# Two copies change their places in ScalarE's order of the first attention

## The chip, the cores and the metric

The program runs on one core of a Trainium2 chip. The metric is the device time of one execution in microseconds (us). A core has five engines with an instruction stream each: TensorE (PE in the profile, with its weight loads shown apart as PEld), VectorE (DVE), ScalarE (ACT), GpSimd (POOL) and SyncE (SP), which here only issues transfers. An engine takes its own stream in the written order; between engines, semaphores decide who may go on.

## The reference, cut to what matters

The whole reference has four layers with a layer norm behind each: an attention with rotary positions, a mixture of experts, a linear attention and a dequantised feed-forward part. The change lies in the first one:

```python
Q = split_heads(x @ wq.T)      # x is (16, 256, 128): 16 heads of 8
K = split_heads(x @ wk.T)
V = split_heads(x @ wv.T)
Q = _rope(Q)
K = _rope(K)
scores = jnp.einsum('bhqd,bhkd->bhqk', Q, K) / dk ** 0.5
scores = jnp.where(causal, scores, -jnp.inf)
probs = jax.nn.softmax(scores, axis=-1)
out = jnp.einsum('bhqk,bhkd->bhqd', probs, V)
...
x = _layernorm(x + out @ wo.T, axis=-1)
```

## The kernel before

The first attention goes through 16 sequences of 256 tokens, one step for each sequence, b. Every engine has a function `step(b)` in which the work of several sequences is interleaved by hand: the scores of sequence b, the row maxima of sequence b+2, the projections of sequence b+4 (called n), the values of sequence b+3 (called values), and the end of sequences b-1 (prev) and b-2 (prev2). The steps go from b = -4, where only the work ahead is valid, to b = 15; the work ahead ends with b = 11 (n) and b = 12 (values).

A step has 12 units, two for each of six pairs p. A unit is one PSUM bank of 128x512 scores. For each pair TensorE makes the scores (`score_pair`, L714, banks 0 and 1), ScalarE takes their exponentials (`exponentials`, L1749) and GpSimd puts zeros above the diagonal (`select`, L1989). The scores of the next pair wait until both exponentials of this one are done. Beside it TensorE makes the pair of scores from which the maxima of b+2 are taken (`max_pair`, L688 and L693, banks 2 and 3), and VectorE reduces both banks (`take_max`, L1233); the next `max_pair` waits for both reductions.

Three chains run through the step besides.

- The query and key of sequence n: TensorE projects them behind pair 1, VectorE multiplies by the rotary table (`rotate`, L1220), GpSimd adds (`add_turned`, L1969), and then the sum is split into three bf16 parts: ScalarE rounds it (`first_part`, L1763), GpSimd takes the remainder (L1974), ScalarE rounds that (`second_part`, L1773), GpSimd takes the third part (`third_part`, L1979). SP then writes the parts to a scratch in HBM (L564) and reads them back in the order of the stacked operand (L573). SP's queue also carries the maxima through a scratch (write L552, read L557), and the scores of the next sequence wait for that read.
- The values: `project_values` (L665) writes bank 6 in pair 2, `copy_values` on ScalarE (L1755) moves them to SBUF, and that frees bank 6. `transpose_values(prev, 1)` on TensorE (L757, in pair 3) writes the same bank and waits for it.
- The normalised tokens: VectorE normalises sequence b-2 (`apply_norm`, L1289, in pair 2), TensorE transposes it into bank 7 (`transpose_norm`, L798, in pair 4), and `copy_tokens` on ScalarE (L1785) moves it to SBUF, which frees bank 7. `transpose_att(prev)` on TensorE (L780, in pair 5) writes bank 7 and waits for that. Behind it in TensorE's stream stand half of the weighted values (`weigh_values(now, 1)`, L734 and L739), the output projection (L786) and the scores of the next sequence.

At the end of VectorE's step stands `split_max` (a CAST at L1241 and three small operations behind it), which splits the finished maxima of b+2. ScalarE's step ends with the issue of the loads of the later stage (`load_later`).

Steps 2 to 9 run in a loop of four on all engines but GpSimd, whose steps are all written out.

Of the kernel before, what the change touches and what calls it, by code (L numbers as in the profile page):

```python
# [105 lines left out]
def wait(eng, sem, value):  # L106

    if not isinstance(value, int) or value > 0:
        eng.wait_ge(sem, value)
# [67 lines left out]
def build(nc, t):  # L177
    ctx = ExitStack()
    with ctx:
# [1527 lines left out]
        def _(act):  # L1707
# [23 lines left out]
            def load_later(b):  # L1731

                if b.fixed():
                    if b.index() == -1:
                        act.dma_start(b1[:, :, :], t["b1"]).then_inc(w1_in, 16)
                    if b.index() in LATER:
                        load_expert(LATER[b.index()])
                elif b.rem % 2 == 0:
                    load_expert(b.quad * 2 - (1 if b.rem == 0 else 0))
                if b.valid():  # L1740
                    load_rows(b)

            def exponentials(b, i):
                g, u = paired(i)
                act.wait_ge(sc_ready, b.count(UNITS, i + 1))
                if u == 0:

                    wait(act, av_ready, b.count(4, g - 3))
                nc.scalar.activation(ET[:, 3 * g + u, :], bank[i % 2][:, :], ACT.Exp, scale=DK0 ** -0.5).then_inc(exp_done, 1)  # L1749

            def copy_values(b):
                act.wait_ge(vp_done, b.count(1, 1))

                wait(act, av_ready, b.count(4, -12))
                nc.scalar.activation(V0[:, b.rem, :, :, 0:DK0],  # L1755
                                     bank[6][:, 0:TPB * D].rearrange("p (t h d) -> p t h d", t=TPB, d=DK0),
                                     ACT.Copy).then_inc(v_copied, 1)

            def first_part(b):
                act.wait_ge(rope_step, b.count(1, 1))  # L1760

                wait(act, scr_out, b.count(16, 0))
                nc.scalar.activation(part(0), qk[:, :, :], ACT.Copy).then_inc(part1, 1)  # L1763

            def copy_av(b, a):
                act.wait_ge(av_ready, b.count(4, 2 * a + 2))

                wait(act, avT_ready, b.count(2, a - 1))
                nc.scalar.activation(av0[:, a], bank[4 + a][:, :], ACT.Copy).then_inc(av_copied, 1)

            def second_part(b):
                act.wait_ge(part_step, b.count(3, 1))
                nc.scalar.activation(part(1), rem1[:, :, :], ACT.Copy).then_inc(part_step, 1)  # L1773

            def copy_att(b):
                act.wait_ge(attT_ready, b.count(1, 1))

                wait(act, wo_ready, b.count(1, 0))
                nc.scalar.activation(attT0[:, :], bank[7][:, 0:S], ACT.Copy).then_inc(attT_copied, 1)

            def copy_tokens(b):
                act.wait_ge(xT_ready, b.count(1, 1))
                at = b.count(S)
                x = XT[:, at:at + S] if b.fixed() else XT[:, bass.ds(at, S)]
                nc.scalar.activation(x, bank[7][:, 0:S], ACT.Copy).then_inc(xT_copied, 1)  # L1785

            def copy_max(b):
                act.wait_ge(nmt_ready, b.count(1, 1))

                wait(act, max_out, b.count(16, -16))  # L1790
                nc.scalar.activation(nmt[:, b.rem % 2, :], bank[6][:, 0:S // 2].bitcast(BF16), ACT.Copy).then_inc(nmt_copied, 1)

            def step(b):
                nxt, prev, prev2 = b.plus(1), b.plus(-1), b.plus(-2)
                values, n = b.plus(AHEAD - 1), b.plus(AHEAD)
                for i in range(UNITS):
                    if b.valid():
                        exponentials(b, i)
                    if i == 1 and nxt.valid():
                        copy_max(nxt)  # L1800
                    if i == 2 and prev.valid():
                        copy_av(prev, 1)
                    if i == 5 and n.valid():
                        first_part(n)
                    if i == 6 and values.valid():
                        copy_values(values)
                    if i == 8 and n.valid():
                        second_part(n)
                    if i == 10 and prev2.valid():
                        copy_tokens(prev2)  # L1810
                if prev.valid():
                    copy_att(prev)
                if b.valid():
                    copy_av(b, 0)
                load_later(b)

            act.wait_ge(consts, 1)
            over_heads(act, step)

# [463 lines left out]
```

## Time and profile before

| | us |
|---|---|
| median of 3 runs | 1162.72 |
| the three runs | 1162.72, 1157.67, 1163.87 |
| the profiled execution, its own time | 1159.59 |
| its span, from the first to the last instruction | 1157.8 |
| first attention in the profiled execution, about | 0 to 311 |

The profiled execution is one of its own; 1.8 us of its time lie outside of the span. Starts in the rows are us from the span's start. A row of a timeline gives start, duration, engine, line, operation, output and input tiles with shapes, the count, and in brackets how long the engine had been idle and whom it waited for.

### The profile page before, as it was taken

How to read it: one execution, taken by the hardware profiler on the slowest of the kernel's cores; microseconds unless marked ns; L12 is line 12 of the kernel's file. 1: busy time of each engine (PE TensorE's matmuls, PEld its weight loads, DVE VectorE, ACT ScalarE, POOL GpSimd, SP SyncE). 2: the span in 40 equal slices, each digit the busy share in tenths (PEclk: the TensorE clock that was granted, in tenths of full speed). 3: DMA queues.
4: the chain of work that ended last, by engine and by line, in shares of the span. 5: the costliest groups of instructions: out<-in, count | busy, mean ns of one | idle time of the engine just before them, and what ended most of it. 6: DMA issues, size and time to landing. Idle time of an engine off the chain costs nothing.

```text
span 1157.8 us, 26839 instructions
## 1 busy us (share of the span) xinstructions
PE 1063.0 (92%) x9568; PEld 794.1 (69%) x9568; DVE 703.2 (61%) x1726; ACT 432.6 (37%) x919; POOL 438.3 (38%) x705
## 2 busy tenths in 40 slices
PE   2789999988799999999899999999999999998996
PEld 1355555545588888888766777767777777775775
DVE  2778888872374444444355666656666676657753
ACT  1256666665431332232443332312322232320364
POOL 4266676744362344532422222222222122201364
PEclk7799999997698999999899999999999999999998
DMA  4545555533301121112200000000000000000001
GB/s 104 105 112 120 117 110 120 118 92 87 96 1 53 51 54 53 51 53 45 96 13 10 10 10 11 11 12 10 8 7 10 10 11 10 10 2 1 1 29 46
DMA packets 60019, 54.20 MB, mean 47 GB/s; under 512 B 8495, under 2 KB 51887, under 8 KB 59895
## 3 DMA queue, kind: packets, MB, share of 16 engines
q1 hardware_dynamic: 45034, 36.85, 13.4%
q0 software_dynamic: 4320, 8.86, 3.1%
q10 hardware_dynamic: 10544, 6.84, 2.1%
q8 instruction: 81, 1.33, 0.5%
q14 instruction: 40, 0.33, 0.1%
HBM read 36.96 MB, written 15.56 MB: 45 GB/s over the span
## 4 chain that ended last, share of the span: by engine, by line
PE 81%; DMA 5%; DVE 4%; ACT 3%; issue 3%; POOL 3%; SPq 1%; ACTq 0%; DVEq 0%; POOLq 0%
PE bank L1032 10%; PE bank L1054 9%; PE bank L1077 8%; PE bank L968 6%; PE bank L1104 5%; PE bank L1039 5%; PE bank L1082 4%; PE bank L945 4%; PE bank L910 3%; PE bank L955 3%; PE bank L734 3%; PE bank L1151 2%; PE bank L895 2%; PE bank L1161 2%; PE bank L943 2%
## 5 line engine op out<-in xcount | busy, mean ns | idle before, releaser
L1538 DVE TENSOR_TENSOR ET<-bank,dtab 128x512 f32<-128x512 f32 x192 | 128.3, 684 | 94.4 <-PE bank L1054 93.9
L1233 DVE TENSOR_REDUCE nm<-bank 128x2 f32<-128x512 f32 (+1 forms) x192 | 122.8, 684 | 47.0 <-PE bank L693 45.3
L1749 ACT ACTIVATE ET<-bank 128x512 f32<-128x512 f32 x192 | 110.1, 596 | 76.0 <-PE bank L714 69.4
L1032 PE MATMUL bank<-xt,wqkv 128*128 128x256 f32 x768 | 123.7, 304 | 11.5 <-POOL xt L2155 5.2
L1032 PEld LDWEIGHTS bank<-xt,wqkv 128*128 128x128 f32 x768 | 102.2, 197 | 36.2 <-issue 19.1
L1989 POOL TENSOR_SCALAR_AFFINE_SELECT ET<-ET 128x256 f32<-128x256 f32 (+1 forms) x192 | 90.8, 483 | 79.1 <-ACT ET L1749 76.9
L1885 ACT ACTIVATE arenaB<-bank 128x512 f32<-128x512 f32 x62 | 37.1, 598 | 223.5 <-PE bank L1082 164.0
L1054 PE MATMUL bank<-arenaA 64*128 64x128 f32 (+1 forms) x1024 | 112.2, 349 | 5.7 <-DVE ET L1538 5.7
L2092 POOL DMA_INDIRECT spare<-x,idx x71 | 67.4, 949 | 114.5 <-PE bank L933 93.5
L1077 PE MATMUL bank<-ET,arenaC 128*64 128x256 f32 (+1 forms) x1024 | 98.6, 335 | 0.0
L1896 ACT ACTIVATE arenaA<-bank,bq 128x256 f32<-128x256 f32 x128 | 60.9, 476 | 98.0 <-PE bank L1032 98.0
L1054 PEld LDWEIGHTS bank<-arenaA 64*128 64x128 f32 x1024 | 76.3, 188 | 28.9 <-issue 13.4
L1077 PEld LDWEIGHTS bank<-ET,arenaC 128*64 128x64 f32 x1024 | 64.1, 138 | 29.1 <-issue 3.0
L968 PE MATMUL bank<-w,arenaB 128*128 x568 | 78.8, 282 | 0.0
L1448 DVE CAST xsT<-bank 128x128 fp32r<-128x128 f32 x71 | 20.7, 292 | 93.2 <-PE bank L933 93.2
L968 PEld LDWEIGHTS bank<-w,arenaB 128*128 128x128 f32 x568 | 69.0, 192 | 0.8
L2123 POOL DMA_INDIRECT lead<-y,idxs x64 | 62.1, 971 | 17.3 <-issue 17.3
L1855 ACT ACTIVATE spare<-bank 128x128 f32<-128x128 f32 x71 | 19.7, 278 | 127.3 <-PE bank L968 127.3
L2129 POOL TENSOR_TENSOR veps<-mv,epsc 128x2 f32<-128x2 f32 x16 | 3.0, 190 | 157.9 <-DVE mv L1492 157.9
L1039 PE MATMUL bank<-wqkv,xt 128*128 128x512 f32 x192 | 61.3, 428 | 0.2
L1896 ACT ACTIVATE arenaA<-bank,bk 128x256 f32<-128x256 f32 x128 | 61.1, 477 | 0.0
L1104 PE MATMUL bank<-wo,arenaB 128*128 128x128 f32 x512 | 59.9, 275 | 0.0
(222 smaller groups left out, 2114.8 us busy)
## 6 DMA issues: line engine op xcount, KB each, us to landing
scr<-arenaC SPq DMA_DIRECT2D x16, 384.0 KB, 3.0
arenaA<-scr SPq DMA_DIRECT2D x32, 192.0 KB
y<-spare SPq DMA_DIRECT2D x71, 64.0 KB
arenaA<-scr SPq DMA_DIRECT2D x32, 128.0 KB
w<-in_w ACTq DMA_DIRECT2D x16, 256.0 KB, 3.2
arenaC<-in_xT SPq DMA_DIRECT2D x16, 128.0 KB, 2.9
arenaA<-scr SPq DMA_DIRECT2D x32, 64.0 KB
X<-in_x ACTq DMA_DIRECT2D x16, 128.0 KB, 4.1
```

The costliest lines, as they stand in the source:

```text
L968: last = nc.tensor.matmul(out, hidT[:, k % 2, c * P:(c + 1) * P], w2[:, bass.ds(e, 1), c, :].rearrange("p o d -> p (o d)"), start=False, s ...
L1032: last = nc.tensor.matmul(ps[:, k * S:(k + 1) * S], wqkv[v][:, k, j * P:(j + 1) * P], x[:, u, :], start=(n == 0), stop=(n == 2))
L1039: last = nc.tensor.matmul(ps[:, :], x[:, u, i * P:(i + 1) * P], wqkv[v][:, 2, half * 512:(half + 1) * 512], start=(n == 0), stop=(n == 2))
L1054: last = nc.tensor.matmul(bank[2 + odd][:, n * n_q:(n + 1) * n_q], QK[rows, b.rem % 2, 1, pair, k0:k0 + P], QK[rows, b.rem % 2, 0, pair, k ...
L1077: last = nc.tensor.matmul(bank[4][rows, (r // 2) * S + k * P:(r // 2 + 1) * S], Vc[:, b.rem % 2, k, h, :], w, start=(k == 0 and r < 2), st ...
L1104: last = nc.tensor.matmul(bank[6][:, i * D:(i + 1) * D], attT[:, c, i * P:(i + 1) * P], wo[:, c, :], start=(c == 0), stop=(c == 7), skip_g ...
L1233: nc.vector.tensor_reduce(out, bank[max_bank(b, i // 2) + i % 2][:, :].rearrange("p (h k) -> p h k", k=keys), axis=AX.X, op=ALU.max, negat ...
L1538: nc.vector.tensor_tensor(ET3[:, j, :].rearrange("p (h q) -> p h q", h=shape[1]), bank[2 + j % 2][:, :].rearrange("p (h q) -> p h q", h=sh ...
L1749: nc.scalar.activation(ET[:, 3 * g + u, :], bank[i % 2][:, :], ACT.Exp, scale=DK0 ** -0.5).then_inc(exp_done, 1)
L1896: nc.scalar.activation(QK[:, nxt.rem % 2, k, j, :], bank[j % 2][:, k * S:(k + 1) * S], ACT.Relu, bias=bias[:, j:j + 1]).then_inc(relu_done, 1)
L1989: nc.gpsimd.affine_select(out=e, in_=e, compare_op=ALU.is_ge, fill=zero, base=0, pattern=[[0, n], [1, P]], channel_multiplier=-1).then_inc ...
L2092: nc.gpsimd.indirect_dma_start(xs[:, k % 4, :], None, x1[:, :], bass.IndirectOffsetOnAxis(ap=idx[:, k:k + 1], axis=0)).then_inc(xs_in[k % ...
```

## The change

On ScalarE, `copy_values` goes from behind the seventh exponential (unit 6) to behind the sixth (unit 5), and `first_part` from behind the sixth to behind the seventh. So the two change places around exponential 6. `copy_tokens` goes from behind the eleventh exponential (unit 10) to behind the tenth (unit 9). No instruction is added or removed, and no other engine's stream changes. The same function serves all steps, those ahead of sequence 0 too, in which there are no exponentials.

```diff
@@ def step(b) of ScalarE
                     if i == 2 and prev.valid():
                         copy_av(prev, 1)
-                    if i == 5 and n.valid():
+                    if i == 5 and values.valid():
+                        copy_values(values)
+                    if i == 6 and n.valid():
                         first_part(n)
-                    if i == 6 and values.valid():
-                        copy_values(values)
                     if i == 8 and n.valid():
                         second_part(n)
-                    if i == 10 and prev2.valid():
+                    if i == 9 and prev2.valid():
                         copy_tokens(prev2)
```

## Rows read from the trace of the kernel before

**Rows 1.** Section 1 of the page: busy time, share and instructions of each engine.
```profile
PE 1063.0 (92%) x9568; PEld 794.1 (69%) x9568; DVE 703.2 (61%) x1726; ACT 432.6 (37%) x919; POOL 438.3 (38%) x705
```

**Rows 2.** Stretches: length, busy time of each engine (instructions), granted clock, DMA share, GB/s.
```profile
268.00:278.00 10.00, 8.43 (x64) 4.16 (x64) 1.15 (x5) 4.85 (x10) 4.32 (x9) 0.50 0.46 137
...
285.00:302.00 17.00, 15.46 (x116) 10.66 (x113) 2.80 (x12) 4.88 (x10) 5.76 (x13) 0.50 0.03 9
```

**Rows 3.** Chain that ended last, step 7: start, us, engine, output, line.
```profile
171.95 0.39 ACT XT L1785
```

**Rows 4.** Timeline of all engines in step 6, from exponential 4 on.
```profile
150.17 1.09 ACT L1749 ACTIVATE ET<-bank 128x512 f32<-128x512 f32 x2 [1.44 <-PE bank L714]
...
150.52 0.61 PE L665 MATMUL bank<-lead,arenaC 128*128 128x128 f32 x4
...
151.50 0.39 PE L714 MATMUL bank<-arenaA 51*128 51x256 bf16 x4
...
151.84 1.22 POOL L1989 TENSOR_SCALAR_AFFINE_SELECT ET<-ET 128x512 f32<-128x512 f32 x2
...
152.00 0.63 ACT L1763 ACTIVATE arenaC<-arenaC 128x512 bf16<-128x512 f32 x1 [0.75 <-POOL arenaC L1969]
...
152.54 0.58 ACT L1749 ACTIVATE ET<-bank 128x512 f32<-128x512 f32 x1
153.02 0.38 ACT L1755 ACTIVATE arenaB<-bank 128x256 f32<-128x256 f32 x1
153.03 1.16 POOL L1974 TENSOR_TENSOR arenaC<-arenaC 128x512 f32<-128x512 f32 x1
153.06 1.28 DVE L1233 TENSOR_REDUCE nm<-bank 128x4 f32<-128x512 f32 x2
153.28 0.60 ACT L1749 ACTIVATE ET<-bank 128x512 f32<-128x512 f32 x1
...
153.45 0.66 PE L757 MATMUL bank<-identf,arenaB 128*128 128x128 f32 x4 [0.56 <-ACT arenaB L1755]
...
155.04 1.29 DVE L1233 TENSOR_REDUCE nm<-bank 128x2 f32<-128x512 f32 x2
155.06 0.41 PE L798 MATMUL bank<-identf,xn 128*128 128x128 f32 x2
...
155.47 0.59 ACT L1749 ACTIVATE ET<-bank 128x512 f32<-128x512 f32 x1
...
156.50 1.15 POOL L1979 TENSOR_TENSOR arenaC<-arenaC 128x512 bf16<-128x512 f32 x1
...
157.12 0.38 ACT L1785 ACTIVATE XT<-bank 128x256 f32 x1
...
157.61 1.22 POOL L1989 TENSOR_SCALAR_AFFINE_SELECT ET<-ET 128x512 f32<-128x512 f32 x2
...
157.64 0.41 PE L780 MATMUL bank<-identf,arenaB 128*128 128x128 f32 x2 [0.51 <-ACT XT L1785]
...
158.39 0.48 DVE L1241 CAST nmp<-nm 128x32 bf16<-128x32 f32 x1
```

**Rows 5.** VectorE's timeline: the reductions of pair 1 in steps 3 and 11.
```profile
103.06 1.29 DVE L1233 TENSOR_REDUCE nm<-bank 128x2 f32<-128x512 f32 x2 [0.79 <-PE bank L693]
...
222.27 1.29 DVE L1233 TENSOR_REDUCE nm<-bank 128x2 f32<-128x512 f32 x2 [0.79 <-PE bank L693]
```

**Rows 6.** Line L1241 as a group: ns min/median/max, first and last start.
```profile
L1241 DVE CAST nmp<-nm x16: 181/488/564, 38.7 to 261.5; 128x32 bf16<-128x32 f32 x16
```

**Rows 7.** TensorE's timeline: first scores of steps 2 and 13.
```profile
84.62 0.39 PE L714 MATMUL bank<-arenaA 51*128 51x256 bf16 x4 [1.12 <-DMA arenaA<-maxscr]
...
248.48 0.39 PE L714 MATMUL bank<-arenaA 51*128 51x256 bf16 x4 [0.89 <-DMA arenaA<-maxscr]
```

**Rows 8.** TensorE's timeline: the transposes of L780 in steps 13 and 14.
```profile
260.65 0.41 PE L780 MATMUL bank<-identf,arenaB 128*128 128x128 f32 x2 [0.45 <-ACT XT L1785]
...
274.43 0.66 PE L780 MATMUL bank<-identf,arenaB 128*128 128x128 f32 x2 [1.05 <-ACT XT L1785]
```

## The prediction

> **What bounds the kernel now.** I began with the busy times. TensorE is busy for 92% of the span and ScalarE for 37% [rows 1], so what ScalarE does costs nothing by itself: the change can act only through what waits for the three moved instructions. The second view was the chain that ended last, read in one full step of the first attention. There the reader sees ScalarE's copy of the tokens on the chain [rows 3]. The third view is the timeline of one whole step, 6, and it carries the working [rows 4].
>
> In that step ScalarE has exponentials 4 and 5 done at 150.17 + 1.09 = 151.26. It then stands for 0.75 us, because `first_part` waits for GpSimd's sum, and starts it at 152.00. Exponential 6 and the copy of the values stand behind it, though both had their data: the scores of pair 3 end at 151.50 + 0.39 = 151.89, the projected values at 150.52 + 0.61 = 151.13. TensorE is idle for 0.56 us ahead of L757 until the copy is through. Later in the step it is idle for 0.51 us ahead of L780, until the copy of the tokens is through, although these tokens were transposed by 155.06 + 0.41 = 155.47, and ScalarE had exponential 9 behind it at 155.47 + 0.59 = 156.06.
>
> So TensorE loses 1.07 us of a step of some 14.9 us to the two copies. But it is not alone at the bound. VectorE reduces the two banks of a pair, TensorE may refill them only then, and VectorE gets the next pair 0.70 us after it gave the last one back (153.06 + 1.28 = 154.34 to 155.04 [rows 4]). Three of the five handovers have no other cover than the small operations of a normalisation, or none. TensorE arriving earlier does not shorten these 0.70 us. VectorE's own loop has two places where it can gain. The first is the handover from pair 0 to pair 1: nine times, from step 3 to step 11, VectorE was idle there, for 0.79 us in the first and in the last of them [rows 5], against a least of 0.70. The second is the CAST that opens `split_max`. Its line takes 181 to 564 ns, with 488 as median, for one and the same shape [rows 6]. In step 6 it runs from 158.39 to 158.87, and GpSimd's selections 10 and 11 end at 157.61 + 1.22 = 158.83 [rows 4]: it ends when GpSimd ends.
>
> **The change part by part.** No instruction is added, removed or changed; the prices are those of shifts.
>
> Values first. After exponential 5 (151.26) the copy finds its values there (151.13), takes its 0.38 us and is gone by about 151.6. L757 then loses its wait of 0.56 us. Exponential 6 no longer stands behind `first_part`. A handover takes about 0.05 us (the copy's end at 153.40, L757 at 153.45), so it starts near 151.93 instead of 152.54 and ends at 152.51. Instructions on ScalarE overlap by about 0.10 us (152.54 + 0.58 against 153.02), so `first_part` runs from 152.41 to 153.04, 0.41 us later than before, and exponential 7 starts at 152.94 instead of 153.28: 0.34 us earlier.
>
> What the later `first_part` delays: GpSimd's remainder, which started at 153.03, directly behind the selections that end at 153.06. It now starts at about 153.09. That is 0.06 us late, and `second_part`, which needs its end (about 154.25), stands behind exponential 8 and does not come before 154.5. This is the cover; without it the delay would be the whole 0.41 us. The scores of pair 4, exponentials 8 and 9, selection 9 and `third_part` all come about 0.35 us earlier, so `third_part` ends at 157.30 instead of 157.65.
>
> Tokens. Behind exponential 9, which then ends near 155.7, the transposed tokens (155.47) are there, or come within 0.1 us while ScalarE has nothing else to do: exponential 10 needs scores that come behind the weighted values, near 156.6. Exponential 11 no longer has the copy ahead of it and comes about 0.3 us earlier, and L780 loses its 0.51 us.
>
> What that gives the loop of VectorE. Selections 10 and 11 stand on GpSimd behind `third_part`, at 157.61 in place and 0.35 us earlier with it; they end near 158.48. The CAST then needs only its least of 0.18 us instead of 0.49: 0.31 us for each step. That the CAST hangs on GpSimd is read from one coincidence of ends; if its length has another reason this term is 0, and its upper bound by the longest of the line is 0.564 - 0.181 = 0.38. I take 0.31. The Trainium skill speaks to this: SBUF — State Buffer, Who interferes with whom, says that a VectorE cast in its two-port mode and a GpSimd instruction exclude each other for a whole instruction, whoever came first. By that rule the term is 0.31 us for each step; without it, and with other reasons for the long CAST, it is 0.
>
> The sum in us, for the profiled execution:
>
> - Steps 2 to 11, nine full rounds of the loop: 9 x 0.31 = 2.8 for the CAST and 9 x (0.79 - 0.70) = 0.8 for the handover of pair 1. Bounds: 0 and 9 x (0.38 + 0.09) = 4.2.
> - Two places where a step's first scores wait for SP's chain of scratch transfers, 1.12 us in step 2 and 0.89 us in step 13 [rows 7]. The chain starts at `third_part` of steps 0 and 11, and in steady steps it is hidden. 2 x 0.35 = 0.7. Bounds: 0, and 1.12 + 0.89 = 2.0.
> - Steps 13, 14 and 15, in which VectorE has little or nothing to reduce and TensorE's wait for the tokens is a pure loss: 0.45 and 1.05 [rows 8], and 1.05 once more in step 15, as in 14. 2.55. Bounds: 0.45 for step 13 alone, and 2.55.
> - The steps before sequence 0 have no exponentials. There `first_part` waits for GpSimd whatever stands ahead of it, and nothing waits for the values so early: 0.
>
> Together 2.8 + 0.8 + 0.7 + 2.55 = 6.85, say 6.8 us. The profiled execution took 1159.59, its span plus 1.8. That lies 3.1 below the median; the mean of the four executions is 1161.0, and I count from it: 1161.0 - 6.8 = 1154.2, say **1154**.
>
> **The rivals.**
>
> *The gain of the steady steps is hidden.* The CAST keeps its length, or SP's chain or another handover holds the step. For it: a short copy whose length moves with a neighbour is thin evidence. Against it: the ends agree to 0.04 us. Left are 0.7 + 2.55 = 3.3 us: 1157.7.
>
> *The chain at its word.* TensorE's 0.56 and 0.51 us come off every step. For it: a copy lies on the chain [rows 3]. Against it: VectorE's handover of 0.70 us, which no TensorE can shorten. 9 x 1.07 + 0.7 + 2.55 = 12.9: 1148.1.
>
> *The clock.* TensorE was granted half clock (1.2 of 2.4 GHz) from 268 to 278 and from 285 to 302, with 8.43 and 15.46 us of TensorE work in them [rows 2]; ahead of the first stretch it had waited repeatedly for exponentials. With fewer waits it may keep its full clock in the first. The same transposes take 0.41 us at full clock and 0.66 at half [rows 8], so the work shrinks by 38%: 8.43 x 0.38 = 3.2 us more, 1151.0; with both stretches 9.1 more, 1145.1. Against it: steps 14 and 15 keep their other waits for exponentials. TensorE: Matmul & The Clock Gate, Part 1, in the Trainium skill says that the grant follows how busy TensorE has lately been; by that rule the time would be one of these two.
>
> *Slower.* `first_part` is now behind exponential 6, and the rounding chain becomes the pace. It decides when exponential 6 starts more than about 0.3 us after 151.93, for then the remainder ends too late for `second_part`. Then `third_part` comes up to one exponential, 0.58 - 0.10 = 0.48 us, later than before instead of earlier. The CAST waits longer by as much, 9 x 0.48 = 4.3, and SP's chain starts later twice, 1.0. Against 2.55 for the tokens that is 2.7 us: 1163.7. For it: the cover of the remainder is exact to 0.06 us. Against it: the scores of exponential 6 end at 151.89, long before.
>
> **How the numbers follow.** Chances: the forecast 0.46, its own range 1152 to 1157.5; the hidden gain 0.25; the chain at its word 0.07; the clock 0.13; slower 0.09. The range runs from 1147.5 to 1162.5: it holds the forecast, the hidden gain, the chain at its word and the clock's first stretch; outside are the second stretch (about 0.06) and most of the slower case, with what the runs before scatter by themselves. A measurement of this kernel can tell about 0.5% from no change, 5.8 us. Faster by more: the upper part of the forecast (0.30 of 0.46), the chain and the clock, 0.50. Within: the rest of the forecast, the hidden gain and most of the slower case, 0.45. Slower by more: 0.05.
>
> **What the profile of the changed kernel would show.** Right: no idle time of L757 for L1755 and of L780 for L1785; L1763 without a wait for GpSimd, or with a far shorter one; the CAST near 0.2 us in steps 3 to 11; steps of about 14.5 us; `third_part` 0.35 us earlier against the reductions of pair 3; the first scores of steps 2 and 13 earlier by some 0.4 and some 4.3 us. Wrong: a CAST that stays near 0.5; steps of 14.8 us with a new wait of L714 for the scratch; a remainder on GpSimd that starts behind an idle time for L1763; half clock in other stretches than 268 to 278 and 285 to 302.

## The result and the profile after

The changed kernel takes 1151.16 us (median of 11 runs, 1148.36 to 1156.35) against 1160.11 us for the kernel before (11 runs beside it, 1152.96 to 1164.37). The ratio of the runs is 0.9917, with a 95% interval of 0.9899 to 0.9936: 9.6 us less, with an interval of 7.4 to 11.7 (the two medians lie 9.0 us apart). Forecast were 1154, inside a range of 1147.5 to 1162.5; the forecast's own range began at 1152. The profiled execution has a span of 1148.3 us against 1157.8.

The busy times of the changed kernel (answer to [rows 1]) hardly move. VectorE has 2.4 us less to do although not one of its instructions was touched; its first CASTs, below, are 3.6 us shorter together (7.1 before, 3.5 after, the 16 of L1241).

```profile
PE 1055.7 (92%) x9545; PEld 791.0 (69%) x9568; DVE 700.8 (61%) x1726; ACT 432.0 (38%) x919; POOL 439.8 (38%) x705
```

Two groups of instructions, L757 and L780 of TensorE; under each stands all the idle time of TensorE ahead of it (us, times):

```profile
L757 PE MATMUL bank<-identf,arenaB x128: 272/273/474, 76.2 to 293.9; 128*128 128x128 f32 x128
...
  issue: 0.8, 3
L780 PE MATMUL bank<-identf,arenaB x32: 272/273/477, 81.9 to 295.0; 128*128 128x128 f32 x32
...
  issue: 0.4, 2
```

Neither waits for ScalarE any more. Before, L757 had waited 14.5 us for the copy of the values (19 times) and L780 7.7 us for the copy of the tokens (14 times), in the same view. The group of `first_part`, ScalarE's L1763, and that of VectorE's first CAST (answer to [rows 6]):

```profile
L1763 ACT ACTIVATE arenaC<-arenaC x16: 621/622/629, 11.7 to 223.4; 128x512 bf16<-128x512 f32 x16
...
  POOL arenaC L1969: 11.6, 3
```

```profile
L1241 DVE CAST nmp<-nm x16: 181/182/404, 39.2 to 257.1; 128x32 bf16<-128x32 f32 x16
```

`first_part` had waited for GpSimd's sum 15 times, 39.4 us in all; 3 times are left. The CAST has 182 ns as its median where it had 488; over steps 3 to 11 alone it is 181 where it was 499.

The timeline of step 6, to be laid beside [rows 4]:

```profile
150.03 0.38 ACT L1755 ACTIVATE arenaB<-bank 128x256 f32<-128x256 f32 x1
...
150.62 1.23 POOL L1989 TENSOR_SCALAR_AFFINE_SELECT ET<-ET 128x512 f32<-128x512 f32 x2
...
150.78 0.60 ACT L1749 ACTIVATE ET<-bank 128x512 f32<-128x512 f32 x1 [0.37 <-PE bank L714]
...
151.27 0.62 ACT L1763 ACTIVATE arenaC<-arenaC 128x512 bf16<-128x512 f32 x1
...
151.51 0.60 PE L757 MATMUL bank<-identf,arenaB 128*128 128x128 f32 x4
...
151.85 1.28 DVE L1233 TENSOR_REDUCE nm<-bank 128x4 f32<-128x512 f32 x2
151.98 1.16 POOL L1974 TENSOR_TENSOR arenaC<-arenaC 128x512 f32<-128x512 f32 x1
...
152.44 0.39 PE L714 MATMUL bank<-arenaA 51*128 51x256 bf16 x4 [0.33 <-ACT ET L1749]
...
153.18 0.39 PE L688 MATMUL bank<-arenaA 48*128 48x256 bf16 x4 [0.35 <-DVE nm L1233]
...
154.40 0.38 ACT L1785 ACTIVATE XT<-bank 128x256 f32 x1
...
154.91 1.16 POOL L1979 TENSOR_TENSOR arenaC<-arenaC 128x512 bf16<-128x512 f32 x1
...
155.76 0.38 PE L780 MATMUL bank<-identf,arenaB 128*128 128x128 f32 x2
155.85 1.29 DVE L1233 TENSOR_REDUCE nm<-bank 128x2 f32<-128x512 f32 x2 [0.24 <-PE bank L693]
...
156.08 1.23 POOL L1989 TENSOR_SCALAR_AFFINE_SELECT ET<-ET 128x512 f32<-128x512 f32 x2
...
157.17 0.18 DVE L1241 CAST nmp<-nm 128x32 bf16<-128x32 f32 x1
```

ScalarE copies the values at 150.03, right after exponentials 4 and 5, and has exponential 6 running before `first_part` at 151.27. L757 starts at 151.51 without an idle time. The tokens are copied at 154.40, in the gap behind exponential 9, and L780 starts at 155.76 without one. GpSimd's last two selections end at 156.08 + 1.23 = 157.31, and VectorE is done with its last reductions only at 155.85 + 1.29 = 157.14, so the CAST meets only the end of a selection and takes 0.18 us, its least. TensorE has waits in their place: 0.33 us for exponential 7 (L714) and 0.35 us for VectorE's maxima (L688), 0.68 us in this step where the two copies had cost 1.07.

The reductions of pair 1 in steps 3 and 11 (answer to [rows 5]), and TensorE's first scores of steps 2 and 13 (answer to [rows 7]):

```profile
102.58 1.29 DVE L1233 TENSOR_REDUCE nm<-bank 128x2 f32<-128x512 f32 x2 [1.09 <-PE bank L693]
...
218.96 1.29 DVE L1233 TENSOR_REDUCE nm<-bank 128x2 f32<-128x512 f32 x2 [0.70 <-PE bank L693]
```

```profile
84.13 0.39 PE L714 MATMUL bank<-arenaA 51*128 51x256 bf16 x4 [0.46 <-DMA arenaA<-maxscr]
...
244.12 0.39 PE L714 MATMUL bank<-arenaA 51*128 51x256 bf16 x4 [1.08 <-DMA arenaA<-maxscr]
```

In the changed kernel the wait ahead of pair 1 is 0.70 us in seven of the nine steps from 3 to 11, and 1.09 and 1.13 in steps 3 and 6.

Eight rounds of the loop took 222.27 - 103.06 = 119.21 us [rows 5], 14.90 each; now 218.96 - 102.58 = 116.38, 14.55 each. The 9.5 us of the span lie as follows: 0.48 ahead of step 3; 2.83 in these eight rounds; 1.05 from there to the first scores of step 13 (26.21 us before, 25.16 now); 4.18 from these to the end of the first attention's last work on TensorE, L809 (248.48 to 311.07 before, 244.12 to 302.53 now); 0.96 in all that follows.

In the steady steps TensorE has its full clock in both kernels; the same window before and after (length, busy time and instructions of PE, PEld, DVE, ACT, POOL, granted clock, DMA share, GB/s):

```profile
102.00:234.00 132.00, 121.97 (x1506) 73.15 (x1494) 117.08 (x264) 87.71 (x179) 92.27 (x166) 1.00 0.54 118
```

```profile
102.00:234.00 132.00, 123.46 (x1538) 74.24 (x1534) 116.83 (x272) 89.59 (x183) 94.53 (x170) 1.00 0.56 123
```

In the last part of the attention the half clock has moved. Windows of the changed kernel over it (answer to [rows 2]; columns as above):

```profile
265.00:268.00 3.00, 2.79 (x28) 1.26 (x30) 0.24 (x1) 1.51 (x4) 1.66 (x5) 0.55 0.27 52
268.00:276.00 8.00, 7.23 (x96) 5.02 (x91) 1.82 (x8) 4.95 (x10) 3.72 (x8) 0.93 0.68 203
276.00:291.00 15.00, 15.00 (x116) 11.30 (x118) 2.32 (x10) 5.17 (x11) 4.50 (x10) 0.56 0.04 12
...
296.00:302.60 6.60, 3.64 (x15) 3.14 (x16) 1.86 (x9) 3.43 (x7) 1.69 (x4) 0.50 0.24 76
```

From 268 to 276 TensorE has its full clock for most of the time (0.93); from 265 to 268, from 276 to 291 and at the end it has half or nearly half (0.55, 0.56, 0.50).

### The profile page after: what moved, and what is told of

Its sections match the earlier page's. It is cut to its first block, busy times and chain, and to the rows that moved or that the text cites. A ratio compares the mean times of both kernels' runs of the same rounds, so it can differ in the third digit from the quotient of the medians.

```text
span 1148.3 us, 26816 instructions
## 1 busy us (share of the span) xinstructions
PE 1055.7 (92%) x9545; PEld 791.0 (69%) x9568; DVE 700.8 (61%) x1726; ACT 432.0 (38%) x919; POOL 439.8 (38%) x705
## 3 DMA queue, kind: packets, MB, share of 16 engines
q8 instruction: 81, 1.33, 0.5%
## 4 chain that ended last, share of the span: by engine, by line
PE 68%; DVE 2%; POOL 1%; issue 1%; ACT 1%; DMA 1%; SPq 0%; ACTq 0%; DVEq 0%; POOLq 0%
PE bank L1032 9%; PE bank L1054 9%; PE bank L1077 8%; PE bank L968 6%; PE bank L1104 5%; PE bank L945 5%; PE bank L1039 5%; PE bank L1082 4%; PE bank L955 3%; PE bank L1151 2%; PE bank L1161 2%; PE bank L910 2%; PE bank L895 2%; PE bank L1096 1%; PE bank L943 1%
## 5 line engine op out<-in xcount | busy, mean ns | idle before, releaser
L1032 PE MATMUL bank<-xt,wqkv 128*128 128x256 f32 x768 | 120.8, 298 | 11.5 <-POOL xt L2155 5.2
L1032 PEld LDWEIGHTS bank<-xt,wqkv 128*128 128x128 f32 x768 | 99.2, 192 | 36.0 <-issue 18.4
```

The source lines that it names most:

```text
L1032: last = nc.tensor.matmul(ps[:, k * S:(k + 1) * S], wqkv[v][:, k, j * P:(j + 1) * P], x[:, u, :], start=(n == 0), stop=(n == 2))
```

## The experiments

All ratios are to the kernel before, from runs beside it on the same chip. The edits are shown shortened, a condition and its call on one line. The table gives, for the profiled execution of each, where the reductions of pair 1 start in step 3 and in step 11, one round worked out from it (the difference over 8), and the median length of VectorE's first CAST in steps 3 to 11.

| kernel | pair 1, steps 3 and 11 | a round, us | CAST, ns | ratio, 95% interval |
|---|---|---|---|---|
| before | 103.06, 222.27 | 14.90 | 499 | 1 |
| changed | 102.58, 218.96 | 14.55 | 181 | 0.9917 [0.9899, 0.9936] |
| values alone | 102.57, 222.70 | 15.02 | 277 | 1.0009 [0.9991, 1.0028] |
| tokens alone | 102.26, 220.85 | 14.82 | 504 | 0.9972 [0.9951, 0.9992] |
| tokens in the last steps | 103.84, 223.19 | 14.92 | 503 | 0.9981 [0.9956, 1.0006] |
| before, CAST as reduction | 102.64, 222.08 | 14.93 | 186 | 1.0000 [0.9980, 1.0021] |
| changed, GpSimd work late | 101.47, 219.61 | 14.77 | 450 | 0.9947 [0.9931, 0.9964] |
| changed, GpSimd work early | 102.62, 219.16 | 14.57 | 181 | 0.9915 [0.9893, 0.9937] |
| changed but for the last steps | 101.87, 217.91 | 14.51 | 181 | 0.9948 [0.9925, 0.9970] |
| changed, norm in another form | 100.71, 217.66 | 14.62 | 181 | 0.9915 [0.9891, 0.9939] |
| before, norm in another form | 104.98, 225.10 | 15.02 | 385 | 1.0013 [0.9993, 1.0033] |
| changed, norm earlier | 102.16, 219.90 | 14.72 | 439 | 0.9940 [0.9912, 0.9969] |
| the same, CAST as reduction | 101.76, 218.52 | 14.60 | 187 | 0.9932 [0.9905, 0.9958] |

The theory under test was that of the prediction: two loops nearly tied, TensorE's over ScalarE's copies and VectorE's own. The rivals were the chain at its word (every wait of TensorE that goes is time won), and the clock.

**The values alone.**

```
-  if i == 5 and n.valid(): first_part(n)
-  if i == 6 and values.valid(): copy_values(values)
+  if i == 5 and values.valid(): copy_values(values)
+  if i == 6 and n.valid(): first_part(n)
```

> The kernel before with the exchange of the value copy and the first rounding alone; the token copy stays behind the eleventh exponential. Two-loop theory (VectorE's loop holds the steady steps): the idle time of L757 for L1755 goes, that of L780 for L1785 stays near 0.5 us in steady steps and 1.05 in steps 14 and 15; the third part comes 0.35 us earlier; the CAST of L1241 falls only partly, to about 0.3 us, since exponential 11 still stands behind the token copy; 9 x 0.19 + 9 x 0.09 + 0.7 = 3.2 us faster in all. Chain at its word (all of TensorE's idle time comes off): 9 x 0.56 + 0.7 = 5.7 us. Clock theory (the gain arises in the last steps): 1 us or less.

Measured: 1160.41 us, 1.0009. It gave nothing, where the theory of two loops wanted 3.2 us and the chain 5.7; only the clock, with at most 1, is left by this run, and the shorter rounds of the kernels below speak against it. The CAST did become shorter (277 ns) and L757 lost its wait, and a round stayed at 14.90 (seven of the eight; one is 15.83 long, with 0.94 us of waiting for an exponential ahead of its scores). The timeline of step 6 of this kernel shows what took the CAST's gain:

```profile
157.62 0.38 ACT L1785 ACTIVATE XT<-bank 128x256 f32 x1
157.79 1.40 POOL L1989 TENSOR_SCALAR_AFFINE_SELECT ET<-ET 128x512 f32<-128x512 f32 x2
...
158.14 0.41 PE L780 MATMUL bank<-identf,arenaB 128*128 128x128 f32 x2 [0.51 <-ACT XT L1785]
...
158.89 0.34 DVE L1241 CAST nmp<-nm 128x32 bf16<-128x32 f32 x1
...
159.27 0.71 PE L786 MATMUL bank<-lead,arenaB 128*128 128x128 f32 x4
...
160.13 0.43 DVE L1269 TENSOR_TENSOR yres<-bank,X 128x256 f32<-128x256 f32 x1 [0.24 <-PE bank L786]
```

TensorE still waits 0.51 us for the tokens ahead of L780. Behind L780 stands the projection L786, and VectorE's next work after the split, the residual L1269, needs its result: it waits 0.24 us, which the kernel before did not have there. In steps 3 to 11 together it waits 8 times, 2.0 us. What VectorE saves at the CAST, it spends waiting for TensorE.

**The tokens alone.**

```
-  if i == 10 and prev2.valid(): copy_tokens(prev2)
+  if i == 9 and prev2.valid(): copy_tokens(prev2)
```

> The kernel before with the token copy behind the tenth exponential alone. Two-loop theory: the idle time of L780 for L1785 goes everywhere; the CAST keeps its length of about 0.49 us, since selections 10 and 11 stand behind a third part that is no earlier; the handover of pair 1 falls to 0.70: 9 x 0.09 + 2.55 = 3.4 us faster. Chain at its word: 9 x 0.51 + 2.55 = 7.1 us. Clock theory: 4.5 us or more, of it less than 1 before step 13.

Measured: 1157.72 us, 0.9972, 3.2 us less. A round has 14.82 us, about the 0.09 of pair 1's handover less (0.70 us from step 4 on). Step 6:

```profile
156.58 1.22 POOL L1989 TENSOR_SCALAR_AFFINE_SELECT ET<-ET 128x512 f32<-128x512 f32 x2
...
157.04 0.71 PE L786 MATMUL bank<-lead,arenaB 128*128 128x128 f32 x4
...
157.35 0.49 DVE L1241 CAST nmp<-nm 128x32 bf16<-128x32 f32 x1
...
158.62 0.42 DVE L1269 TENSOR_TENSOR yres<-bank,X 128x256 f32<-128x256 f32 x1
```

This is the mirror image. The projection is early (its end at 157.75 is 0.87 us ahead of L1269), L1269 does not wait for it, and now the CAST holds: it ends at 157.84, 0.04 us after GpSimd's selections at 156.58 + 1.22 = 157.80.

**The tokens in the last three steps alone.**

```
+  last = b.fixed() and b.index() >= 13
-  if i == 10 and prev2.valid(): copy_tokens(prev2)
+  if i == (9 if last else 10) and prev2.valid(): copy_tokens(prev2)
```

> The kernel before with the token copy behind the tenth exponential in steps 13, 14 and 15 alone. All theories: nothing moves before step 13 (first scores at 248.5). Two-loop theory: 2.55 us faster, all of it after 260. Clock theory: 4.5 us or more, with half clock in other or shorter stretches between 262 and 311 than before.

Measured: 1157.48 us, 0.9981, 2.2 us less with an interval of -5.1 to +0.7. It fits the 2.55 us of these steps; the interval excludes neither nothing nor the 4.5 of the clock theory.

**The kernel before with the CAST as a reduction.** VectorE's term by itself, with no ScalarE instruction moved:

```
-  nc.vector.tensor_copy(nmp[:, :, 0, :], nm[:, :, :])
+  nc.vector.tensor_reduce(nmp[:, :, 0, :], nm[...] as (t, h, 1), axis=AX.X, op=ALU.max)
```

> The kernel before, with the first cast of the split written as a reduction over one element, the form that ran at 0.68 us beside GpSimd in every step. It should take some 0.2 us in place of 0.48 and so give VectorE the 0.3 us of the prediction's main term, with nothing else touched. If TensorE's waits for the two ScalarE copies hold the step of 14.85 us by themselves, as the swap alone (1.001) and the pair (0.992) suggest, nothing comes of it: 0.999 to 1.001. If the two loops simply add, nine steps of 0.3 us: 0.9977.

Measured: 1160.96 us, 1.0000. Step 6:

```profile
157.41 1.22 POOL L1990 TENSOR_SCALAR_AFFINE_SELECT ET<-ET 128x512 f32<-128x512 f32 x2
157.44 0.41 PE L780 MATMUL bank<-identf,arenaB 128*128 128x128 f32 x2 [0.51 <-ACT XT L1786]
...
158.19 0.19 DVE L1241 TENSOR_REDUCE nmp<-nm 128x32 bf16<-128x32 f32 x1
...
158.57 0.71 PE L786 MATMUL bank<-lead,arenaB 128*128 128x128 f32 x4
...
159.43 0.42 DVE L1270 TENSOR_TENSOR yres<-bank,X 128x256 f32<-128x256 f32 x1 [0.32 <-PE bank L786]
```

The operation takes 0.19 us while GpSimd's selections run on to 158.63, so the 0.3 us are won in full. They are lost 1.2 us later, to L1270's wait of 0.32 us for L786 (8 times, 2.1 us in steps 3 to 11). This is the cleanest answer to the prediction's main term: the CAST's 0.31 us are worth nothing (the interval allows 2.3 us of the 2.8 at most) while TensorE waits for the tokens.

**The changed kernel with more work on GpSimd,** the same 0.40 us copy, once behind `third_part` ahead of the last selections, once ahead of the sum of the turned halves, where GpSimd waits some 1.0 us:

```
+  nc.gpsimd.tensor_copy(scratch, minus_half)    # 128x256
```

> The changed kernel with one more copy of 128x256 on GpSimd behind each third part, so ahead of selections 10 and 11; its result is not used. Two-loop theory: the copy takes about 0.4 us, selections 10 and 11 end later by as much, the CAST of L1241 is longer by the same 0.4 us, and each of nine steady steps is longer by that: 9 x 0.4 = 3.6 us slower than the changed kernel, a ratio to the kernel before near 0.995. If the CAST's length has another reason than GpSimd, or if the steps are held elsewhere: the CAST stays at 0.18 us, and the time stays that of the changed kernel, a ratio of 0.992.

> The changed kernel with the same extra GpSimd copy as in e5, put ahead of the sum of the turned halves, where GpSimd waits some 1.0 us in every step and VectorE is not held by it. If e5 lost its time because GpSimd's late selections hold the shared port in front of VectorE's first cast, this one costs nothing: ratio 0.992 to the kernel before (as the change itself), the cast at 0.18 us. If any extra GpSimd work costs the 2 to 3 us that e5 lost, 0.995.

Measured: late 1153.19 us, 0.9947; early 1149.83 us, 0.9915. Early it costs nothing. Late it brings the CAST's wait back, and with it 0.22 us of a round. In step 6 of the late one the CAST ends at 156.86, 0.04 us after the selections at 155.60 + 1.22 = 156.82:

```profile
155.25 0.40 POOL L2033 COPY moec<-mhalf 128x256 f32<-128x256 f32 x1
...
155.60 1.22 POOL L1989 TENSOR_SCALAR_AFFINE_SELECT ET<-ET 128x512 f32<-128x512 f32 x2
...
156.41 0.45 DVE L1241 CAST nmp<-nm 128x32 bf16<-128x32 f32 x1
```

So in the changed kernel the CAST does hold the step. It is the one place where its length counts.

**The changed kernel, but tokens as before in the last three steps.**

```
+  last = b.fixed() and b.index() >= 13
-  if i == 9 and prev2.valid(): copy_tokens(prev2)
+  if i == (10 if last else 9) and prev2.valid(): copy_tokens(prev2)
```

> The changed kernel, but steps 13 to 15 copy the tokens behind the eleventh exponential as before. The swap alone gave 1.001 and the early tokens alone 0.997, of which the last three steps alone gave 0.998. If the gain needs both edits in the steady steps, because either wait of TensorE holds the step at 14.85 us by itself, this keeps some 7 of the 9.5 us: 0.994, with steady steps of 14.45 us and first scores of step 13 near 244 us. If the edits add up, it has only what the swap and the early tokens of the steady steps gave by themselves, about 1 us: 0.999.

Measured: 1152.38 us, 0.9948, 6.0 us less (3.5 to 8.7), with rounds of 14.51 us. The two edits do not add up: in the steady steps 0 for the one, some 1 for the other (3.2 less the 2.2 of the last steps, both with wide intervals), 6.0 for both. The rounds say the same with less scatter: 14.90 us but for the one long round, 14.82, and 14.51. Against the changed kernel's 9.6 us, the last three steps are worth 3.6 here.

**The normalising pair in another form,** in the changed kernel and in the one before:

```
-  nc.vector.tensor_scalar(xn_i, yres_i, mean_i, rstd_i, ALU.subtract, ALU.mult)
+  nc.vector.scalar_tensor_tensor(xn_i, yres_i, mean_i, rstd_i.to_broadcast([P, D]),
+                                 op0=ALU.subtract, op1=ALU.mult)
```

 By the theory that VectorE's loop, of which they are a part, now sets the step, each of nine steps loses up to 0.7 us until the next wait (the scratch transfer ahead of the scores, or TensorE, 94% busy) binds: 0.987 to the kernel before, 0.985 at best. If TensorE or ScalarE sets the step of the changed kernel, 0.992 as the change itself.

> The same edit in the kernel before. It takes some 0.7 us of VectorE's time out of each steady step, more than the 0.3 us of the cast. If TensorE's two waits for ScalarE's copies each close a loop of 14.85 us by themselves, nothing comes of it: 0.999 to 1.001. If VectorE's loop alone held the step, as the prediction's main term has it, up to 0.7 us in each of nine steps: 0.995.

Measured: 1148.86 us, 0.9915, in the changed kernel, and 1160.70 us, 1.0013, in the one before. Neither answers its question, since the edit did not do what it was made for: the expectation took it that the form with a third tensor is not held by GpSimd's selections, and the trace shows that it is. Step 6 of the changed kernel with it:

```profile
148.70 1.45 DVE L1289 SCALAR_TENSOR_TENSOR xn<-yres,mv,rstd 128x128 f32<-128x128 f32 x2
148.73 1.28 POOL L1990 TENSOR_SCALAR_AFFINE_SELECT ET<-ET 128x512 f32<-128x512 f32 x2
```

The pair takes 1.45 us beside the selections where it had 1.33, and 0.61 us in step 14, where GpSimd is idle. The new form has two inputs in SBUF, and it is held as well.

**The normalising pair earlier,** ahead of the turning product, and then also with the CAST as a reduction:

```
-  if p == 1 and n.valid(): rotate(n)
-  if p == 2 and prev2.valid(): apply_norm(prev2)
+  if p == 1 and prev2.valid(): apply_norm(prev2)
+  if p == 1 and n.valid(): rotate(n)
```

> The changed kernel with the two normalising instructions moved from behind the third pair's reductions to a place ahead of the product that turns the queries and keys, where GpSimd is idle for 1.0 us in every step. If they are long only because GpSimd's selections hold the port, they take 0.6 us there in place of 1.33, and VectorE alone would gain 0.7 us a step: 0.987. Against that the turning, the rounding chain behind it and GpSimd's last selections come 0.6 us later, which can bring the wait of the first cast back (0.3 us, up to 1 us of a step). By the theory that VectorE's loop sets the step of the changed kernel the two together give 0.988 to 0.996; if TensorE sets it, 0.992.

> The kernel of e10 (0.994, with the normalising pair at 0.59 us and the first cast back at 0.43 us) with the cast written as in e4 (0.19 us beside GpSimd's selections). It frees VectorE of both of its waits for the port, some 0.75 us a step against the changed kernel. If VectorE's loop alone set the step of the changed kernel: 0.986 to 0.988. If TensorE, whose scores the third pair's reductions already wait for in e10 (0.81 us), now sets it, no more than the 0.25 us a step that e10 lost to the cast comes back: 0.991 to 0.993.

Measured: 1153.61 us, 0.9940, and 1152.18 us, 0.9932. VectorE's timeline of step 6 in the first:

```profile
147.71 0.59 DVE L1289 TENSOR_SCALAR xn<-yres,mv,rstd 128x128 f32<-128x128 f32 x2
...
151.51 1.29 DVE L1233 TENSOR_REDUCE nm<-bank 128x4 f32<-128x512 f32 x2 [0.81 <-PE bank L693]
...
156.85 0.41 DVE L1241 CAST nmp<-nm 128x32 bf16<-128x32 f32 x1
```

The pair takes 0.59 us, as hoped. But 0.81 us of idle time for TensorE's scores stands ahead of the third pair now, and the CAST is back at 0.41 us, since the rounding chain starts later. With the CAST freed too, VectorE is rid of 0.7 us of work and of both delays beside GpSimd, and a round still takes 14.60 us. In that kernel, from 102 to 234, TensorE is busy for 124.77 of 132.00 us. So in the changed kernel a longer CAST costs time (the late GpSimd work), but less work on VectorE gains none. That fits a second tie, of TensorE and VectorE at some 14.5 us; it is not shown, since this edit also delays the rounding chain. None of the versions tried is faster than the change itself.

## Why the prediction was right, and where it was not

*What bounds the kernel:* right. The two waits of TensorE were removed, 1.07 us in step 6, and a steady round became 0.35 us shorter, not 1.07. The chain at its word would have given 14.90 - 1.07 = 13.83 us a round; none of the thirteen kernels came near.

*Values, tokens and the rounding chain:* right in order and nearly in size. In [rows 4] `third_part` starts 156.50 - 153.06 = 3.44 us after the reductions of pair 3, now 154.91 - 151.85 = 3.06: 0.38 earlier, forecast 0.35. The remainder starts at 151.98, 0.13 us after the selections are done (150.62 + 1.23 = 151.85) with `first_part` done at 151.89; forecast were 0.06. `second_part` still starts right behind exponential 8 (153.36, the exponential's end at 153.46), so the cover held and the slower rival did not come. That the CAST hangs on GpSimd, which the prediction read from one coincidence, is borne out: see the last section.

*The main term, nine times 0.31 + 0.09 us:* right in size, 0.35 us measured a round in place of 0.40 (14.51 us, 0.39 less, in the execution of the changed kernel but for the last steps, whose steady steps are the same); wrong in what earns it, so the size is in part luck. The prediction gave it to the CAST, which the earlier `third_part` shortens, and did not ask what the instruction behind the split, L1269, waits for. The reduction in place of the CAST (1.0000) and the values alone (1.0009) show that a shorter CAST earns nothing by itself: the tokens' wait, through L780 and L786, holds VectorE at L1269 as long as the CAST did. The tokens alone show the other half, the CAST holding while TensorE is early. The timeline of the kernel before, where step 6 ends, shows how close the two are; the prediction had not read these rows:

```profile
158.77 0.71 PE L786 MATMUL bank<-lead,arenaB 128*128 128x128 f32 x4
...
159.34 0.19 DVE L1247 TENSOR_TENSOR nmp<-nmr,nmp 128x32 bf16<-128x32 f32 x1
...
159.65 0.42 DVE L1269 TENSOR_TENSOR yres<-bank,X 128x256 f32<-128x256 f32 x1
```

TensorE has the projection done at 158.77 + 0.71 = 159.48, VectorE the split at 159.34 + 0.19 = 159.53, and L1269 can start only behind both. Where it waited for L786, in the kernels with the values alone and with the reduction, it started 0.15 us after the end of L786; here it is 0.17. Either loop alone gives 14.9 us, within 0.05. The swap shortens the one and the tokens the other. The prediction named both loops, but priced the steady steps by VectorE's alone.

*The scratch chain, 0.7 us:* the numbers fit better than the mechanism does. The first scores of step 2 came 0.49 us earlier, with a wait of 0.46 instead of 1.12. But `third_part` of step 0 started at 67.53, later than the 67.21 before, since the first scores of sequence 0 came 0.80 us later in this execution (54.77 against 53.97). In the kernel with the tokens of the last steps alone, which has the code of the kernel before up to step 13, they came at 54.81, so this is scatter. Counted from these first scores `third_part` is 0.48 us earlier, and SP's issue of the read L573 follows that of the write L564 by 3.18 us instead of 3.87, which nothing in the sum foresaw. At step 13 the wait did not become shorter (1.08 against 0.89), and its first scores came 4.36 us earlier, against 4.3 forecast; counted from the first scores of sequence 0 it is 5.16.

*The last three steps, 2.55 us:* too large, as far as the traces can tell. The timed runs give 2.2 us (-0.7 to 5.1) in the kernel before and 3.6 in the changed one, both with whatever the clock did. One trace cannot price it, since the length of this part, from the first scores of step 13 to the end of L809, goes with the clock that TensorE was granted in it:

| kernel | tokens in these steps | from, to | length, us | granted clock |
|---|---|---|---|---|
| before | late | 248.48, 311.07 | 62.59 | 0.74 |
| changed but for the last steps | late | 242.95, 301.67 | 58.72 | 0.83 |
| before, CAST as reduction | late | 247.34, 311.69 | 64.35 | 0.71 |
| changed | early | 244.12, 302.53 | 58.41 | 0.80 |
| tokens in the last steps | early | 248.51, 305.88 | 57.37 | 0.82 |
| tokens alone | early | 247.96, 312.04 | 64.08 | 0.69 |

The first two rows copy the tokens at the same place in these steps and differ by 3.9 us. A straight line through all thirteen kernels gives 0.48 us for each 0.01 of the clock, and at the same clock 1.5 us less with early tokens (1.2 to 1.8), an estimate from these traces. All three waits of the sum are gone, since L780 waits for ScalarE nowhere in the changed kernel; why only part of them is earned stays open.

*The clock:* it was a rival, and it is a part. The measured 1151.16 lies just outside the forecast's own range of 1152 to 1157.5, at the rival's 1151.0, and one of the prediction's own signs of being wrong, half clock in other stretches than before, came. It has next to no part in the gain from step 2 up to step 13, where both kernels have the full clock (1.00 from 102 to 234, and 1.00 from 240 to the first scores of step 13 and beyond). In the profiled execution 4.18 - 2.55 = 1.63 us of the last steps, and the 0.96 us behind them, have no step of the sum. The timed runs on record show the size. Over the 95 of the kernel before that stand beside the experiments, the time falls by 0.9 us for each 0.001 of the mean granted clock (correlation -0.90). Their mean clock is 0.9547 and their mean time 1160.0 us; the 11 runs of the changed kernel have 0.9575 and 1151.5. By that line some 2.5 of these 8.5 us go with the clock, and some 6.1 are left at the same clock, near the 6.85 of the sum. This is an estimate: no experiment held the clock still, and what raised it no run here shows.

## What to carry to other kernels

Where two engines wait for each other once a round, look for a tie before pricing edits one by one: a wait that goes can be worth nothing alone and its full price with another. In the trace, a tie shows as a consumer that starts within a few tenths of a microsecond of the ends of two producers on different engines. Order a helper engine's queue by when each instruction's data come and who waits for it: here two reorderings of a 37% busy engine gave 0.8%.

## What the runs showed of the hardware

VectorE's 128x32 CAST took 0.18 us at the least. Seven kernels have it longer in the steady steps (before, values alone, tokens alone, tokens in the last steps, GpSimd work late, norm in another form before, norm earlier); in steps 2 to 11 of all seven, 70 cases of 0.21 to 0.54 us, it ended 0.02 to 0.05 us after GpSimd's selections. The same work as a reduction took 0.18 to 0.19 us in these steps of the two kernels that have it, and ended 0.11 to 0.29 us before the selections did. The Trainium skill, SBUF — State Buffer, Who interferes with whom, says both, a lock for a cast in its two-port mode and none for a reduction, and the runs agree.

Not expected was that the normalising pair is held in either form: 1.33 us as `tensor_scalar` (0.59 us with GpSimd idle), 1.45 us as `scalar_tensor_tensor` (0.61 us with GpSimd idle). The same section of the Trainium skill says that a VectorE instruction with two inputs in SBUF contends with a GpSimd instruction that reads SBUF; the second form agrees with it.

TensorE's granted clock was 1.00 (the full 2.4 GHz) from 102 to 234 in all thirteen kernels. In the last three steps, with stretches at half and at full clock, it was 0.69 to 0.83 on average, and from one execution to the next the time went with it, as told under the clock above.
